# Batch 2's heads transposed earlier, and the row maxima of batches 1 to 3 moved through GpSimd's queue, in a decoder layer on one core

## The diff under test

Three things change. First, the step `A1.qkT.2` moves from behind `A2.st6.1` to straight behind `A1.shT1.1`, which is also ahead of the mask step `B.build.0`. Second, for batches 1 to 3 the maxima's store and load leave SyncE's queue and stand at the same steps of GpSimd's, with semaphores of their own; batch 0's stay with SyncE. The two `shT` lines of `PACED_BY` go. Third, `W.u1` and `W.v7` move from behind `A2.st12.1` to behind `A1.d1.2` (their pace point is now the second `d` tile of batch 2), and `W.u2` from ahead of `A1.shT1.2` to behind `A1.shin1.2`.

```diff
@@ -68,24 +68,24 @@
-    A1.qkT.2 A2.st7.1 B.rest.0 A2.pv0.1 A2.pv1.1 A2.st8.1 A2.cx.1 B.sc0.0 A2.nm0.1 A2.st9.1 A2.st10.1 B.tr0.0
-    B.sc1.0 A2.st11.1 A2.st12.1 W.u1.0 W.v7.0 B.sc2.0 A1.qsin.2 B.tr1.0 A2.xpb.1 A2.st13.1 A2.st14.1 A2.k2T.1
...
+    A1.d15.1 A1.qkn.2 A2.st0.1 A2.st1.1 A1.shT1.1 A1.qkT.2 A1.shin1.1 B.build.0 A2.st2.1 A2.st3.1 A2.st4.1 A2.st5.1
...
+    A2.oT.1 B.sh3.0 A1.d3.2 B.tr4.0 A2.proj.1 A2.ln1.1 B.sc5.0 B.pv0.0 A1.d4.2 A2.x1T.1 A1.d5.2 B.sh4.0 B.nm0.0
...
@@ -148,8 +148,7 @@
     return points
 
 
-PACED_BY = {("A1", "qsin"): ("qs_in", 64, 0, 0), ("A1", "d"): ("sa_full", 16, 1, 1), ("A1", "shT0"): ("m_in0", 16, 0, 16),
-            ("A1", "shT1"): ("m_in1", 16, 0, 16), ("A2", "st"): ("st_full", 16, 1, 1), ("A2", "q2T"): ("qz_in", 32, 0, 32),
+PACED_BY = {("A1", "qsin"): ("qs_in", 64, 0, 0), ("A1", "d"): ("sa_full", 16, 1, 1), ("A2", "st"): ("st_full", 16, 1, 1), ("A2", "q2T"): ("qz_in", 32, 0, 32),
             ("B", "sc"): ("sc_full", NQB, 1, 1)}
 PACE = pace_points()
 
@@ -416,7 +415,7 @@
             "ma_full", "ma_free", "mb_full", "mb_free",
 
-            "stack_fill", "sa_full", "negm1_ok", "m_out0", "m_out1", "m_in0", "m_in1", "st_full", "exp1", "ve1_ok", "rs1_ok", "x1_ok",
+            "stack_fill", "sa_full", "negm1_ok", "m_out0", "m_out1", "m_in0", "m_in1", "later_m_out0", "later_m_out1", "later_m_in0", "later_m_in1", "st_full", "exp1", "ve1_ok", "rs1_ok", "x1_ok",
 
             "cT_in", "spk_ok", "spq_ok", "pk_out", "pq_out", "pattern_ok", "z_fill", "qz_fill", "kz_fill", "qh_fill", "kz_in", "qh_in", "qz_in", "z_ok", "both_ok", "gt_full0", "gt_full1", "first_ok", "last_ok", "sc_full", "copied", "maxed", "shifted",
             "exp2", "ve2_ok", "rs2_ok", "x2_ok",
@@ -505,8 +504,10 @@
 
             def shift_rows_in(b, a):
 
+                if b > 0:
+                    return
                 sh = shift_a[b, a]
-                sp.wait_ge(s[f"m_out{a}"], b * 16 + 16)
+                sp.wait_ge(s[f"m_out{a}"], 16)
                 load(QSs[b % 2][96:97, 8 * a:8 * a + 8, :].rearrange("o h (q t) -> o h q t", q=TT), sh.rearrange("q h t -> h q t").unsqueeze(0), f"m_in{a}")
 
             def q_k_out(b):
@@ -748,6 +751,19 @@
                 g.tensor_tensor(out=xpb[:, :, :], in0=x_tok[:, :, :],
                                 in1=pbias[:, :].unsqueeze(1).broadcast_to([P, TT, C]), op=ALU.add).then_inc(s["xpb_ok"], 1)
 
+            def later_shift_rows(b, a):
+
+                if b > 0:
+                    pool.wait_ge(s["ma_free"], a_full(b, f"shiftT{a}"))
+                    pool.dma_start(shift_a[b, a].rearrange("q h t -> (q h) t"), nmT[:, a, :]).then_inc(s[f"later_m_out{a}"], 16)
+
+            def later_shift_rows_in(b, a):
+
+                if b > 0:
+                    pool.wait_ge(s[f"later_m_out{a}"], b * 16)
+                    pool.dma_start(QSs[b % 2][96:97, 8 * a:8 * a + 8, :].rearrange("o h (q t) -> o h q t", q=TT),
+                                   shift_a[b, a].rearrange("q h t -> h q t").unsqueeze(0)).then_inc(s[f"later_m_in{a}"], 16)
+
             def root2(b, t):
                 if b == LAST and t == 0:
                     pool.wait_ge(s["ma_full"], a_full(b, "pv1"))
@@ -768,7 +784,7 @@
             turns({
                 ("A1", "qkT"): late_constants, ("A1", "k"): constants,
                 ("A1", "qkn"): lambda b: root(rn[:, :], n2c[:, :], "n2c_ok", "rn_ok", b + 1),
-                ("A2", "xpb"): add_bias,
+                ("A2", "xpb"): add_bias, ("A1", "shT"): later_shift_rows, ("A1", "shin"): later_shift_rows_in,
                 ("A2", "ln"): lambda b, _: root(rs1[:, :], ve1[:, :], "ve1_ok", "rs1_ok", b + 1),
                 ("B", "ln"): root2,
                 ("B", "rk"): scatter_rows, ("W", "bl"): blank_store, ("W", "u"): up_weights, ("W", "pk"): picks_of_both, ("W", "v"): down_weights,
@@ -844,7 +860,9 @@
                     .then_inc(s["v1_ok"], 1)
 
             def shifts(b, a):
-                wait(act, f"m_out{a}", b * 16)
+                if b == 1:
+                    act.wait_ge(s[f"m_out{a}"], 16)
+                wait(act, f"later_m_out{a}", b * 16 - 16)
                 a_out(b, f"shiftT{a}", nmT[:, a, :], MAb[0:TT * H // 2, 0:P])
 
             def exp1(b, u):
@@ -1424,7 +1442,10 @@
 
                 hp, kt = divmod(u, 2)
                 if u % 8 == 0:
-                    pe.wait_ge(s[f"m_in{u // 8}"], b * 16 + 16)
+                    if b == 0:
+                        pe.wait_ge(s[f"m_in{u // 8}"], 16)
+                    else:
+                        pe.wait_ge(s[f"later_m_in{u // 8}"], b * 16)
                 bank = score_bank("st", b, u)
                 mm(SA[:, bank, :], KSs[b % 2][:, hp, kt * P:(kt + 1) * P], QSs[b % 2][:, column_a(0, hp):column_a(1, hp) + 1:4, :], start=True, stop=True).then_inc(s["st_full"], 1)
```

More of the change, by code:

```diff
@@ L70 @@
     A1.qkv.2 A1.shT0.1 A1.shin0.1 A2.x1T.0 A1.d8.1 A1.d9.1 A1.d10.1 A1.d11.1 A2.q2T.0 A1.d12.1 A1.d13.1 A1.d14.1
-    A1.d15.1 A1.qkn.2 A2.st0.1 A2.st1.1 A1.shT1.1 A1.shin1.1 B.build.0 A2.st2.1 A2.st3.1 A2.st4.1 A2.st5.1 A2.st6.1
-    A1.qkT.2 A2.st7.1 B.rest.0 A2.pv0.1 A2.pv1.1 A2.st8.1 A2.cx.1 B.sc0.0 A2.nm0.1 A2.st9.1 A2.st10.1 B.tr0.0
-    B.sc1.0 A2.st11.1 A2.st12.1 W.u1.0 W.v7.0 B.sc2.0 A1.qsin.2 B.tr1.0 A2.xpb.1 A2.st13.1 A2.st14.1 A2.k2T.1
-    A2.st15.1 B.sc3.0 B.tr2.0 B.sh0.0 A2.pv2.1 A2.pv3.1 B.sh1.0 A1.d0.2 B.tr3.0 A1.d1.2 A2.nm1.1 A1.d2.2 B.sc4.0
@@ new lines @@
+    A2.st6.1 A2.st7.1 B.rest.0 A2.pv0.1 A2.pv1.1 A2.st8.1 A2.cx.1 B.sc0.0 A2.nm0.1 A2.st9.1 A2.st10.1 B.tr0.0
+    B.sc1.0 A2.st11.1 A2.st12.1 B.sc2.0 A1.qsin.2 B.tr1.0 A2.xpb.1 A2.st13.1 A2.st14.1 A2.k2T.1 A2.st15.1 B.sc3.0
+    B.tr2.0 B.sh0.0 A2.pv2.1 A2.pv3.1 B.sh1.0 A1.d0.2 B.tr3.0 A1.d1.2 W.u1.0 W.v7.0 A2.nm1.1 A1.d2.2 B.sc4.0 B.sh2.0
+    A2.oT.1 B.sh3.0 A1.d3.2 B.tr4.0 A2.proj.1 A2.ln1.1 B.sc5.0 B.pv0.0 A1.d4.2 A2.x1T.1 A1.d5.2 B.sh4.0 B.nm0.0
+    A2.q2T.1 A1.d6.2 A1.d7.2 B.tr5.0 A1.vcp.2 A1.qkv.3 B.sc6.0 B.sh5.0 A1.d8.2 A1.d9.2 B.tr6.0 A1.qkn.3 B.sc7.0
```

12 lines of the change are left out of this document (added).

## The computation

```
x = layernorm(x + self_attention(x))        # 16 heads of 8; q and k normalised over all 128 features,
                                            # scores / temperature, softmax, projection and bias
x = layernorm(x + cross_attention(x, ctx))  # 16 heads of 8, causal mask, relative positions:
                                            # softmax((q k^T + skew(q Er^T)) / sqrt(8)) v
x = layernorm(x + ffn(x))                   # router picks the one best of 8 experts per token:
                                            # (a * sigmoid(g)) w2 + b2, with a, g = x w1 + b1, hidden 512
```

## Where the time went without the edit

| | us |
|---|---|
| three runs, median (lowest, highest) | 295.65 (293.5, 297.48) |
| the profiled execution, in all | 292.46 |
| its span, first to last instruction | 290.7 |
| TensorE busy, of the span | 237.0 (82%) |
| VectorE busy | 201.2 (69%) |
| ScalarE busy | 140.9 (48%) |
| GpSimd busy | 91.7 (32%) |
| mean granted TensorE clock, share of 2.4 GHz | 0.909 |

### Its profile

The page is one execution under the profiler, slowest core; times in us unless marked ns, Lnnn a source line. Parts: engine busy times, 40 slices in busy tenths (PEclk is TensorE's granted clock), DMA queues, the critical chain, the costliest instruction groups (busy, mean ns, idle before and its releaser), DMA issues.

```text
span 290.7 us, 8050 instructions
## 1 busy us (share of the span) xinstructions
PE 237.0 (82%) x3171; PEld 173.4 (60%) x3171; DVE 201.2 (69%) x579; ACT 140.9 (48%) x326; POOL 91.7 (32%) x128
## 2 busy tenths in 40 slices
...
GB/s 65 223 395 163 102 194 141 19 129 90 165 255 56 55 153 34 94 131 236 126 106 116 3 40 57 204 113 111 194 164 50 38 19 178 186 165 358 145 7 0
DMA packets 30036, 36.92 MB, mean 127 GB/s; under 512 B 6967, under 2 KB 23333, under 8 KB 29616
## 3 DMA queue, kind: packets, MB, share of 16 engines
...
...
## 4 chain that ended last, share of the span: by engine, by line
PE 34%; issue 20%; DVE 17%; POOL 12%; DMA 8%; ACT 5%; SPq 1%; POOLq 1%; ACTq 0%; DVEq 0%
POOL out L783 5%; DVE negm L1089 5%; PE SB L1534 4%; DMA shift_a<-nmT 4%; POOL rs L778 3%; PE SA L1429 3%; PE MB L1350 3%; PE SA L1414 3%; PE MA L1440 3%; PE MA L1350 2%; DVE negm L1168 2%; DMA KS<-parts_a 2%; PE MA L1370 2%; PE SB L1529 2%; PE SB L1553 2%
## 5 line engine op out<-in xcount | busy, mean ns | idle before, releaser
L1089 DVE TENSOR_REDUCE negm<-SA 128x2 bf16<-128x512 f32 x64 | 41.2, 687 | 11.7 <-PE SA L1414 11.4
L856 ACT ACTIVATE P<-SA 128x512 f32<-128x512 f32 x64 | 35.9, 599 | 15.9 <-PE SA L1429 14.6
L1168 DVE TENSOR_REDUCE negm<-MB 128x4 bf16<-128x512 bf16 x32 | 22.0, 687 | 9.0 <-PE MB L1350 8.9
L803 ACT ACTIVATE Sb<-SB 128x512 bf16<-128x512 f32 x22 | 13.1, 597 | 26.8 <-PE SB L1534 26.5
L741 POOL TENSOR_TENSOR rs<-ve,half 128x2 f32<-128x2 f32 (+1 forms) x9 | 6.1, 680 | 61.6 <-DVE ve L1050 61.6
L1440 PE MATMUL MA<-P,V 128*32 128x256 f32 x256 | 18.1, 418 | 0.4 <-ACT qkT L803 0.4
L1529 PE MATMUL SB<-QH,KZ 128*128 128x64 bf16 x320 | 17.0, 196 | 1.2 <-DMA QH<-parts_b 0.7
L894 ACT ACTIVATE P2b<-SB 128x1024 f32<-128x1024 f32 x14 | 14.1, 1022 | 6.9 <-PE SB L1553 6.8
L1553 PE MATMUL SB<-identb,negm 128*128 128x128 bf16 x176 | 15.7, 230 | 2.1 <-DVE negm L1168 1.9
L1414 PE MATMUL SA<-w_sb 96*128 96x256 bf16 x64 | 13.2, 310 | 4.3 <-DVE negm L1089 4.1
L783 POOL DMA_INDIRECT out<-P,token x15 | 15.3, 1018 | 3.8 <-issue 3.1
...
## 6 DMA issues: line engine op xcount, KB each, us to landing
...
w_sb<-in_w POOLq DMA_DIRECT2D x8, 512.0 KB, 4.9
...
w_sb<-parts_a SPq DMA_DIRECT2D x8, 192.0 KB, 3.9
parts_b<-SpB SPq DMA_DIRECT2D x8, 192.0 KB, 2.6
KZ<-parts_b SPq DMA_DIRECT2D x8, 192.0 KB, 3.6
...
P2b<-in_w SPq DMA_DIRECT2D x3, 512.0 KB
```

What stands on the lines that cost most here:

```text
L856: a.activation(P1[:, grp % 2, kt, 2 * i:2 * i + 2, :].rearrange("p h t -> p (h t)"), SA[:, bank_a("st", b, u), :], ACT.Exp).then_inc(s["ex ...
L1089: v.tensor_reduce(out=negm1[:, hp // 4, qt, :, hp % 4], in_=SA[:, bank_a("d", b, u), :].rearrange("p (g k) -> p g k", g=2), axis=AX.X, op= ...
L1168: v.tensor_reduce(out=negm2[:, qb, :], in_=MBb[:, 0:512].rearrange("p (c k) -> p c k", c=4), axis=AX.X, op=ALU.max, negate=True).then_inc( ...
```

## Forecast, written ahead of the run

The prediction took DMA waits around 64 to 86 us, with SyncE blocked by the maxima's store, as the bound; -0.9 -2.6 -0.8 +0.4 -0.3 = -4.2 us gave 291.4 us, range 286.8 to 296.5.

## On the chip

The kernel now needs 1.2% less time.

Twenty runs of the changed kernel have a median of 293.31 us (287.49 to 297.42), twenty of the kernel before, taken beside them, 294.56 us (291.38 to 299.81). The ratio is 0.9876, 95% interval 0.9827 to 0.9925: a gain of 0.7 to 1.7%, not to be told from none by the 2% bound. The ratios in this document are taken over each kernel's fast runs, those within 1.5% of its fastest; over all twenty of each the medians stand at 0.9958 and the means at 0.9935, a gain of about half a per cent. The forecast was 291.4 us, the range 286.8 to 296.5. The profiled execution took 291.45 us (span 289.7, before 290.7).

What follows compares the result with a forecast made beforehand.

Steps and rivals of the forecast that it cites:

- rival 4: Half the gain is spent later on a wait hidden behind another, place unnamed: sum -2, 293.6 us; chance 0.12.
- Heads of batch 2: At batch 2's first d tile, heads reach TensorE in time and the 2.59 us stall for KS goes: -2.6 us.
- The clock: From 87 to 93 us, the granted clock's dip behind the stall goes: -0.8 us (0 to -1.7).
- Maxima of batch 1: At batch 1's tile 8, the wait for the second maxima goes with GpSimd's queue: -0.9 us; first maxima nothing.
- Rival 1: Maxima's store gains nothing on GpSimd's queue and takes as long as now: sum -0.7, 295.0 us; chance 0.13.
- A free hop: One maxima store or load on GpSimd's queue takes 2.9 us from issue to landing, 5.8 us a pair.
- rival 2: GpSimd's hops are long, 4.9 us each, so maxima come late: sum +11.8, 307 us; chance 0.1.
- Batch 2, first: Batch 2's first maxima, wanted at 113.36 us, pair in at 113.2: 0, between -1.0 and +3.8 us.
- Batch 2, second: Batch 2's second maxima, store behind a GpSimd root, 123.2 against 122.79: +0.4 us, from 0 to +4.4.
- Batch 3, first: Batch 3's first maxima, pair in at 158.9 against 161.04, removing a 0.30 us wait: -0.3 us.
- Batch 3, second: Batch 3's second maxima, store behind a root, pair in at 172.9 against 173.92: 0.
- I let the head start live to the end: From 95 to 190 us TensorE or VectorE are busy nearly all the time, so the summed gain, -4.2 us, lasts.

Runs made afterwards that it cites:

- the repetition: The changed kernel unchanged, timed once more beside the kernel before on one chip with other runs: 293.52 us, ratio 0.9953.
- the transposes alone: Kernel before with only batch 2's transposes and split moved ahead of the mask; weights and maxima stay: 290.52 us, ratio 0.9898.
- the two with QH behind it: New order, maxima on SyncE, batch 0's QH loads behind batch 1's second maxima store: 290.22 us; with batch 3's heads also turned early: 288.32 us.
- the order alone: Changed kernel's new order with all maxima left on SyncE's queue, against the kernel before: 287.72 us, 0.9825; again on another chip 290.16 us, 0.9884.
- the late weights: Changed kernel with W.u3, W.pk0 and W.u4 moved behind batch 3's second d tile: 294.44 us, 0.9984.
- the two with early heads: New order, maxima on SyncE, batch 3's transposes and split moved earlier: 287.44 us; with QH also behind the maxima's store: 288.32 us.

## Afterwards

### Why the prediction was right, and where it was not

- *The total.* A gain of 1.4% was forecast; measured were 1.2% (ratio), 0.4% (medians of all twenty), 0.5% (the repetition, and the means of all runs). The median of 293.31 lies inside the stated range but nearer to rival 4 (293.6) than to the forecast, and the range also held the 295.65 of no change at all. That the number came out is in good part luck: terms that failed cancelled, and the profile of after found a higher clock where none was forecast. Of the prediction's own signs those of the heads came (stores before 70, no wait for KS, clock 1.0 around 85), but so did three of the signs of being wrong: a store landing after 6.7 us near 64, a wait of 1.65 us at batch 2's tile 0, and a head start that was gone by 161 us.
- *Heads of batch 2* (-2.6): right in size and mechanism. The wait of 2.59 is gone, and the transposes alone do it. The last load landed at 79.3 us (80.1 was taken). The price of the transposes was put at 0.8: the weighing starts 69.51 - 62.82 = 6.69 us behind tile 0, not 6.17, thus 0.5.
- *The clock* (-0.8): the dip behind the stall is gone, but the gain was given back at other places in these profiles; no run isolates it. The largest gain lay ahead of the stall: from tile 8 of batch 1 to the first `d` tile of batch 2 before took 10.60 us without the stall (clock 0.87), the first profile of after 9.21 (1.00), its second and third 10.3 and 10.4 (0.83, 0.84). Thus up to 1.4 us came in the place of the maxima's 0.9, which did not.
- *Maxima of batch 1* (-0.9): wrong. The step "in full traffic 4.0 + 2.9" took the nearest small GpSimd DMA for the store; it measured 6.7 + 2.1. Rival 1's store time was the right one, while its sum (-0.7, 295.0) assumed the later tile 8 to reach `d` only at 84.4. The traces show 6.7 from GpSimd's queue and 6.91 from SyncE's in the same traffic. The Trainium skill, "DMA: Bandwidth & Descriptors", section on issuing engines not being separate queues, says that the DMAs of all issuers run on the same 16 engines and that another issuer saves only issue time; these two landings agree. Its section on queues, rings and completion order bears on it too: the semaphore increment is a strongly ordered write and lands only after every earlier write of that DMA engine, across its queues. The store's landing 0.2 us behind QH in twelve profiles, and 0.3 to 0.4 behind Z in the two with QH behind it, agrees; the passing that the prediction leaned to was not seen in any.
- *A free hop* was put at 2.9 and measured 1.6 (store) and 1.8 to 2.5 (load), so rival 2 (307 us) never came near: its 4.9 was that of 512 KB.
- *Batch 2, first* (0): the store took 4.2 us in traffic, and TensorE, 3 us earlier there, waits 1.65 where it waited 1.02.
- *Batch 2, second* (+0.4): 0, since the short hop made up for the root ahead of it.
- *Batch 3, first* (-0.3): wrong. In traffic the store took 6.1 to 6.6 us in the three profiles of after, not 2.9, and TensorE waited 0, 1.26 and 0.71 us.
- *Batch 3, second* (0): wrong. The step set 172.9 against 173.92, and that row is tile 10; tile 8 of before stands at 170.50. Against 170.50 the step's own numbers give +2.4 us, not 0; that much did not come, since the pair took 3.7 to 3.9 us there and not 5.8. With the measured hops the root ahead of the store costs the 0.3 us found above.
- *"I let the head start live to the end"*: wrong, and rival 4 named it without a place. The place is batch 3's first `d` tile. It waits 1.5 to 2.3 us in nine of the thirteen profiles of changed kernels; the others are one of the order alone (0.44), the late weights (1.04) and the two with early heads (0). A slow SyncE issue among the heads' stores (last section) has a part in it: the 0.44 is of the only profile with these stores at their old place in which there was none.
- *Half of the change was weighed as a whole.* The sum gave the queue -0.9 +0.4 -0.3 = -0.8 us; the runs say that on top of the new order it costs, about 4 us by the means. The change would be better without it.
